# Minus the row maxima written into the scores' banks by ScalarE and VectorE instead of by a TensorE product

## The diff under test

The products with `pick` stay in a unit's first step (b = 0). For the other seven, TensorE makes the repeated maxima once per unit in the `rows` banks (`repeat_max`, in the fourth section of the unit before), VectorE copies them to SBUF (`neg_rep`), and the scores' banks are filled from there ahead of the three products, which add to what they find: in even steps ScalarE fills both heads, in odd steps ScalarE one head and VectorE the other. The row product that follows the repeat waits until the copy is out of the bank. Left out of the diff are the declarations of four semaphores.

```diff
@@ -300,6 +300,7 @@
         half_max = sb("half_max", [P, 2, 2, QB_U, 2])
         row_max = sb("row_max", [P, 2, C])
         neg_max = sb("neg_max", [P, 2, HALF], F32R)
+        neg_rep = sb("neg_rep", [P, 2, HALF])
         v_keys = sb("v_keys", [P, 2, BLK, HEADS * C])
         prob = sb("prob", [P, RING, 2, HALF])
         sums = sb("sums", [P, 2, 2, HALF])
@@ -385,6 +390,11 @@
         def projected(p, group, n):
 
             return p * 4 * GROUPS + group * 4 + n
+
+        def filled(p, t):
+
+            u, b = divmod(p * SLOTS + t, STEPS_U)
+            return u * (STEPS_U - 1) + b, u * (STEPS_U // 2) + (b + 1) // 2
 
         def unit_of(d):
 
@@ -467,6 +477,17 @@
                     act.activation(prob[:, t % RING, :, :], scores[t % 2][:, :, :], ACT.Exp,
                                    scale=float(C) ** -0.5).then_inc(s_exp, 1)
 
+                def fill(p, t):
+
+                    u, b = divmod(p * SLOTS + t, STEPS_U)
+                    if b == 0:
+                        return
+                    if b == 1:
+                        act.wait_ge(s_rep_in, u + 1)
+                    wait(act, s_exp, p * SLOTS + t - 1)
+                    heads = slice(0, 1 if b % 2 else 2)
+                    act.activation(scores[t % 2][:, heads, :], neg_rep[:, heads, :], ACT.Copy).then_inc(s_fill_act, 1)
+
                 def high(p, at, use):
 
                     kind, group, half = use
@@ -513,6 +534,9 @@
                         for t in (2 * sec, 2 * sec + 1):
                             probabilities(p, prev, t)
                         project(p, at, projected_in(sec, prev, more))
+                        for t in (2 * sec + 2, 2 * sec + 3):
+                            if t < SLOTS or more:
+                                fill(p, t)
                         if s == 0 and (u > 0 or prev):
                             leave(p, u - 1)
                         if ("sum", u - 1) == closing_in(sec, prev, more):
@@ -541,6 +565,7 @@
                 plain("q", 1)
                 for i in range(4):
                     values(0, START, ("v", 1, i))
+                fill(0, 1)
                 bodies(act, body)
                 leave(PAIRS - 1, UNITS - 1)
                 reciprocals(PAIRS - 1, LAST, UNITS - 1)
@@ -582,6 +607,15 @@
                                       ps[:, 0:P].unsqueeze(1).broadcast_to([P, QB_U, P]),
                                       k.const("neg_diag").rearrange("r (j q) -> r j q", j=QB_U),
                                       ALU.mult).then_inc(s_free, 1)
+
+                def keep_rep(u):
+                    dve.wait_ge(s_rep, u + 1)
+                    dve.tensor_copy(neg_rep[:, :, :], rows_ps[:, :, :]).then_inc(s_rep_in, 1)
+                    dve.wait_ge(s_rep_in, u + 1)
+
+                def fill(p, t):
+                    wait(dve, s_exp, p * SLOTS + t - 1)
+                    dve.tensor_copy(scores[t % 2][:, 1, :], neg_rep[:, 1, :]).then_inc(s_fill_dve, 1)
 
                 def scale_unit(p, at, d):
                     m, g, half = unit_of(d)
@@ -623,8 +657,12 @@
                                 row_maximum(p + 1, r - SLOTS)
                             if i == 0 and s == SUM_AT + 1 and (u > 0 or prev):
                                 scale_unit(p, at, u - 1)
+                        if s == SEC_U - 1 and (u + 1 < UNITS or more):
+                            keep_rep(p * UNITS + u + 1)
                         if made is not None and made[0] in ("k", "q"):
                             low(p, at, made)
+                        if 2 * sec + 3 < SLOTS or more:
+                            fill(p, 2 * sec + 3)
                         if made is not None and made[0] == "fold":
                             residual(p, p - made[1], at, made[1], made)
                         if sec in COND_IN and more:
@@ -716,6 +754,8 @@
                     row_maximum(0, r)
                     if r == STEPS_U - 1:
                         max_rows(0, START, 0)
+                keep_rep(0)
+                fill(0, 1)
                 bodies(dve, body)
                 scale_unit(PAIRS - 1, LAST, UNITS - 1)
                 add_groups(PAIRS - 1, UNITS - 1)
@@ -775,12 +815,23 @@
                         pe.wait_ge(s_hi, projected(p, group, 3 + half))
                     ahead = 1 if p == 0 and r < STEPS_U else 0
                     wait(pe, s_rows_free, p * SLOTS + r - ahead)
+                    if i == 2:
+                        wait(pe, s_rep_in, p * UNITS + u)
                     start = half * HALF + j * P
                     for x in range(2):
                         rows = head_rows(x)
                         mm = pe.matmul(rows_at(p, r)[:, x, :], q_hi[rows, group % 2, start:start + P],
                                        k_hi[rows, group % 2, half_cols(kh)], start=True, stop=True)
                     mm.then_inc(s_rows, 1)
+
+                def repeat_max(p, at, u):
+
+                    pe.wait_ge(s_free, p * per_body + at["mt", u] + 1)
+                    pe.wait_ge(s_rows_free, min(p * SLOTS + (u + 1) * STEPS_U + 2, PAIRS * SLOTS) if at is not START else ROWS_AHEAD)
+                    for x in range(2):
+                        rows = head_rows(x)
+                        mm = pe.matmul(rows_ps[:, x, :], pick[rows, :], neg_max[rows, u % 2, :], start=True, stop=True)
+                    mm.then_inc(s_rep, 1)
 
                 def key_scores(p, at, prev, t):
                     u, b = divmod(t, STEPS_U)
@@ -794,16 +845,23 @@
                         else:
                             pe.wait_ge(s_free, START["mt", 0] + 1)
 
-                    wait(pe, s_exp, p * SLOTS + t - 1)
                     g, keys, queries = group % 2, slice(b * P, (b + 1) * P), half_cols(half)
-                    for x in range(2):
-                        rows = head_rows(x)
-                        pe.matmul(scores[t % 2][:, x, :], pick[rows, :], neg_max[rows, u % 2, :], start=True, stop=False)
+                    if b == 0:
+                        wait(pe, s_exp, p * SLOTS + t - 1)
+                        for x in range(2):
+                            rows = head_rows(x)
+                            pe.matmul(scores[t % 2][:, x, :], pick[rows, :], neg_max[rows, u % 2, :], start=True, stop=False,
+                                      skip_group_check=True)
+                    else:
+                        by_act, by_dve = filled(p, t)
+                        pe.wait_ge(s_fill_act, by_act)
+                        if b % 2:
+                            pe.wait_ge(s_fill_dve, by_dve)
                     for left, right in ((k_hi, q_hi), (k_lo, q_hi), (k_hi, q_lo)):
                         for x in range(2):
                             rows = head_rows(x)
                             mm = pe.matmul(scores[t % 2][:, x, :], left[rows, g, keys], right[rows, g, queries],
-                                           start=False, stop=right is q_lo)
+                                           start=False, stop=right is q_lo, skip_group_check=True)
                     mm.then_inc(s_s, 1)
 
                 def with_values(p, t):
@@ -869,6 +927,9 @@
                         rows_ahead(p, t + 1, more)
                         make(p, at, projected_in(sec, prev, more))
                         for s in (t - PV_LAG, t + 1 - PV_LAG):
+                            u = sec // SEC_U + 1
+                            if s == t + 1 - PV_LAG and sec % SEC_U == SEC_U - 1 and (u < UNITS or more):
+                                repeat_max(p, at, u)
                             if s >= 0:
                                 with_values(p, s)
                             elif prev:
@@ -907,6 +968,7 @@
                         values(0, 0, START, ("v", 1, r - 1))
                     if r == STEPS_U - 1:
                         max_transposed(0, START, 0)
+                repeat_max(0, START, 0)
                 pe.wait_ge(s_tmp, 4)
                 bodies(pe, body)
                 for t in range(SLOTS - PV_LAG, SLOTS):
```

More of the change, by code:

```diff
@@ L356, in attention_phase @@
         s_olog = sem("s_olog")
+        s_rep = sem("s_rep")
+        s_rep_in = sem("s_rep_in")
+        s_fill_act = sem("s_fill_act")
+        s_fill_dve = sem("s_fill_dve")
         GN_FIRST, GN_REST = slice(0, 1), slice(1, PAIRS)
```

## The program it belongs to

```python
scale = np.float32(Cc) ** (-0.5)
def cross_attn(qx, kx, vx):
    wts = jnp.einsum('bechw,becij->behwij', qx, kx) * scale
    wts = wts.reshape(Bc // 2, HEADS, Hc, Wc, Hc * Wc)
    wts = jax.nn.softmax(wts, axis=-1)
    wts = wts.reshape(Bc // 2, HEADS, Hc, Wc, Hc, Wc)
    return jnp.einsum('behwij,becij->bechw', wts, vx)
h_a = cross_attn(q_a, k_b, v_b)
h_b = cross_attn(q_b, k_a, v_a)
```

## Baseline

| | |
|---|---|
| median of 3 runs | 2518.32 us (2517.84 to 2521.8) |
| the profiled execution | 2514.9 us |
| its span | 2512.9 us, granted clock 0.981 |
| PE busy | 2373.8 us (94%) |
| VectorE, ScalarE, GpSimd busy | 1625.3 (65%), 1297.1 (52%), 1769.0 us (70%) |
| products with `pick` (L801) | 1024 instructions, 202.2 us busy |
| row maxima (L570) | 508 instructions, 621.9 us busy |

### Its profile

The page is one execution under the profiler, slowest core; times in us unless marked ns, Lnnn a source line. Parts: engine busy times, 40 slices in busy tenths (PEclk is TensorE's granted clock), DMA queues, the critical chain, the costliest instruction groups (busy, mean ns, idle before and its releaser), DMA issues. The chain is left out here.

```text
span 2512.9 us, 50428 instructions
## 1 busy us (share of the span) xinstructions
PE 2373.8 (94%) x20744; PEld 1401.4 (56%) x20744; DVE 1625.3 (65%) x2114; ACT 1297.1 (52%) x2024; POOL 1769.0 (70%) x1095
## 2 busy tenths in 40 slices
PE   6989999999999999999999969999999999998698
PEld 3544545445444445454454447777777777777232
DVE  5776666666666766766666446766667666676477
ACT  3545555555555555455555536565665656654221
POOL 3767777777777777777777837777777777776132
PEclk9999999999999999999999979999999999999799
DMA  4000000000000000000000000000000000000021
GB/s 112 1 9 1 1 9 1 1 10 1 9 1 1 9 1 1 9 1 1 9 1 1 1 14 2 10 10 2 10 2 10 10 2 10 2 10 2 17 51 43
DMA packets 8788, 25.29 MB, mean 10 GB/s; under 512 B 1776, under 2 KB 1776, under 8 KB 8560
## 3 DMA queue, kind: packets, MB, share of 16 engines
q1 hardware_dynamic: 8272, 20.75, 3.4%
q10 hardware_dynamic: 288, 1.32, 0.2%
HBM read 11.57 MB, written 4.19 MB: 6 GB/s over the span
## 5 line engine op out<-in xcount | busy, mean ns | idle before, releaser
L436 POOL TENSOR_TENSOR sums<-sums,prob 128x1024 f32<-128x1024 f32 x384 | 921.2, 2399 | 259.7 <-ACT prob L467 228.9
L570 DVE TENSOR_REDUCE half_max<-rows 128x2 f32<-128x1024 f32 x508 | 621.9, 1224 | 360.4 <-PE rows L781 359.2
L467 ACT ACTIVATE prob<-scores 128x1024 f32<-128x1024 f32 x512 | 497.6, 1024 | 410.1 <-PE scores L805 403.0
L820 PE MATMUL o_acc<-prob,v_keys 128*64 128x512 f32 x2048 | 486.0, 595 | 0.0
L1667 POOL TENSOR_TENSOR da_mask<-consts,da_high 128x512 fp32r<-128x512 f32 x256 | 303.9, 1187 | 227.3 <-DVE da_low L1494 131.0
L1667 POOL TENSOR_TENSOR da_mask<-consts,da_low 128x512 fp32r<-128x512 f32 x256 | 294.7, 1151 | 0.0
L820 PEld LDWEIGHTS o_acc<-prob,v_keys 128*64 128x64 f32 x2048 | 142.1, 137 | 254.5 <-issue 227.9
L781 PE MATMUL rows<-k_hi,q_hi 64*128 64x512 f32 x1016 | 232.5, 454 | 21.1 <-DVE half_max L570 20.8
L781 PEld LDWEIGHTS rows<-k_hi,q_hi 64*128 64x128 f32 x1016 | 95.6, 184 | 211.9 <-issue 149.2
L436 POOL TENSOR_TENSOR sums<-prob 128x1024 f32<-128x1024 f32 x64 | 151.6, 2369 | 84.6 <-ACT prob L467 84.6
L1532 DVE TENSOR_TENSOR weights<-bank,g 128x512 f32<-128x512 f32 x256 | 159.3, 684 | 72.2 <-ACT bank L1406 69.5
(11 more groups left out here) (238 smaller groups left out, 3696.1 us busy)
## 6 DMA issues: line engine op xcount, KB each, us to landing
taps<-taps SPq DMA_DIRECT2D x16, 256.0 KB, 2.9
X<-in_x_dram SPq DMA_DIRECT2D x6, 512.0 KB, 11.5
h_cond<-in_L_conv_q_cond_dram SPq DMA_DIRECT2D x16, 128.0 KB, 2.7
x_swap<-X SPq DMA_DIRECT2D x16, 128.0 KB, 2.4
out_dram<-X SPq DMA_DIRECT2D x16, 128.0 KB, 2.4
out_dram<-y_swap SPq DMA_DIRECT2D x16, 128.0 KB, 2.4
X<-in_x_dram SPq DMA_DIRECT2D x4, 256.0 KB, 4.4
h_cond<-in_L_conv_k_a_cond_dram SPq DMA_DIRECT2D x8, 128.0 KB, 2.7
```

The source lines that it names most:

```text
L436: pool.tensor_tensor(sums[:, u % 2, :, :], so_far, prob[:, t % RING, :, :], ALU.add).then_inc(s_sum, 1)
L467: act.activation(prob[:, t % RING, :, :], scores[t % 2][:, :, :], ACT.Exp, scale=float(C) ** -0.5).then_inc(s_exp, 1)
L570: dve.tensor_reduce(half_max[:, u % 2, :, i // 2, i % 2], rows_at(p, r)[:, :, :], AX_X, ALU.max).then_inc(s_rows_free, 1)
L820: mm = pe.matmul(o_acc[head_rows(x), :], v_keys[:, 1 - m, b, h * C:(h + 1) * C], prob[:, t % RING, x, :], start=(b == 0), stop=(b == STEPS ...
```

## A guess before measuring

TensorE was taken to bound the attention: 84 us would go if nothing waited, but waits on VectorE around unit boundaries make each unit net 0.5 us slower, 32 us over 64 units, so 2548 us (2470 to 2600), slower 0.64.

## On the chip

Change in run time: +5.0%.

The changed kernel takes 2646.48 us (median of 4 runs, 2644.14 to 2647.61) against 2518.29 us: 1.0505 times as long, with a 95% interval of 1.0486 to 1.0523. That is 128 us slower, beyond the forecast range. The profiled execution has a span of 2645.3 us and a mean granted clock of 0.974, before 0.981.

What follows compares the result with a forecast made beforehand.

Steps and rivals of the forecast that it cites:

- the sum per unit: Per unit, 0.6 us gained in two undisturbed sections, 1.0 to 1.3 lost around the boundary: net 0.5 slower, 32 us over 64.
- TensorE bounds the attention, and a pair of products there costs 0.23 us: In the attention, TensorE runs without real pause; 448 steps at 0.23 us removed are 103 us, 64 repeat pairs add 19.
- The undisturbed second and third sections keep 0.6 us a unit of what is removed: Of 0.46 us removed ahead of a section's second row product about 0.3 is kept; 0.6 us per unit in two sections.
- The third section's fill delays the write of the maxima and costs 0.3 to 0.5 us: VectorE's odd half fill, about 0.6 us, delays the minus-maxima write and the next section's first row maximum, taking back 0.3 to 0.5.
- The fourth section grows from 5.24 to about 6.1 us, more without a projection: Repeat follows both row maxima, and the next unit's first row product waits for its 1.2 us copy: about 6.1 us, not 5.24.
- The next unit's first section loses 0.4 us: Behind the repeat's copy VectorE still has the low part (0.75 us) and the fill, delaying the next maximum: another 0.4 us.
- ScalarE's fills just fit: ScalarE's fills, 1.0 and 0.6 us by the exponential's length, just fit.
- The other side: VectorE's slack before the unit's boundary absorbs the copy, the boundary costs only half: about 2485 us; faster given 0.28.

## Review

### Why the prediction was right in sign and wrong in size

The forecast was 2548 us (2470 to 2600), slower; the change measured 2646, slower by 128 us where 30 had been forecast. The main cause is a chain through VectorE: TensorE's row products wait for VectorE's row maxima and for its copy of the repeated maxima out of the same banks (98.7 us of waiting, 17.5 before), and what the change puts into VectorE's queue lengthens it. Step by step, each added to the one before, by the ratios to the kernel before, with 2518 us as 100%: removing the products alone gave back 1.07%, 27 us; the repeat without its copy cost 1.22%, 31 us; the copy and what waits for it 2.73%, 69 us; the fills 2.17%, 55 us, some of it the clock (below). Together 128 us.

The step that failed is the sum per unit (two heads, 512 queries). It set 0.6 us gained in the second and third sections against 1.0 to 1.3 lost around the unit's boundary, that is in its fourth section and the next unit's first. Gained were 0.10, and lost were 2.2 (17.66 us an image pair of 8 units). The first miss is 0.5 x 64 = 32 us, the second about 1.1 x 64 = 70 us; more than half of the second stands in three sections in which VectorE has other work, which the sum left out, the falls of the clock there included. That the kernel would be slower, and mostly by the waits of the row products, was forecast rightly; the size was not.

- **TensorE bounds the attention, and a pair of products there costs 0.23 us: right, but the next limit was close.** With the products removed and the row maxima cut to a quarter, the kernel took 2408.4 us (ratio 0.957), and an ordinary section lost 0.47 us, both of its pairs of products. With the products removed and the maxima left whole it took 2487.6 us: only 27 of the 103 us (448 steps at 0.23) came back.
- **The undisturbed second and third sections keep 0.6 us a unit of what is removed: wrong in size, and this hid 0.5 us a unit, 32 us.** They kept 0.10 (per image pair of 8 units, 1.40 us gained in the second sections and 0.59 lost in the third). The forecast saw the second row product wait for the first maximum, but it took the rest of the section as unchanged. The second and third sections of one unit in the timeline of the changed kernel show more:

```profile
828.05 0.50 PE L823 MATMUL rows<-k_hi,q_hi 64*128 64x512 f32 x2
828.13 0.69 DVE L618 COPY scores<-neg_rep 128x512 f32<-128x512 f32 x1
...
828.74 1.22 DVE L595 TENSOR_REDUCE half_max<-rows 128x2 f32<-128x1024 f32 x1
...
830.01 0.51 PE L823 MATMUL rows<-k_hi,q_hi 64*128 64x512 f32 x2
...
830.44 1.08 PE L799 MATMUL wide<-h_cond,attention_weights 128*64 128x512 f32 x4
...
835.91 0.68 DVE L628 TENSOR_TENSOR o_new<-o_raw,wide 128x512 f32<-128x512 f32 x1
836.05 0.49 PE L823 MATMUL rows<-k_hi,q_hi 64*128 64x512 f32 x2
...
836.70 1.08 PE L799 MATMUL wide<-h_cond,attention_weights 128*64 128x512 f32 x4 [0.15 <-DVEq L630]
```

  The fill at 828.13 pushes the maximum, so that the second row product starts 1.96 us in (1.82 where nothing was filled); after that halt the projection follows 0.43 us behind it, where 0.33 us was usual. In the third section the projection waits for the `wide` bank until VectorE's scaling (835.91 to 836.59) gives it free: a second wait behind the first, which the forecast had not priced. With the products removed and nothing added the third sections gained nothing either (42.84 us an image pair against 42.72).
- **The third section's fill delays the write of the maxima and costs 0.3 to 0.5 us: too much.** In the units whose third section has a low part, the fourth section's second row product starts 2.14 us in with the fill and 2.00 without, 0.14 us; in most others the fill moves nothing (2.00 either way).
- **The fourth section grows from 5.24 to about 6.1 us, more without a projection: right, a little low.** It measured 6.35 and 6.21 us with a projection, and 5.81 instead of 4.37 without.
- **The next unit's first section loses 0.4 us: too little.** Ordinary ones lost 0.58 to 0.67, and the third unit's, ahead of which VectorE's queue has neither a low part nor other such work, gained 0.22; the mean over an image pair is 6.84 / 8 = 0.86.
- **Not in the sum at all: VectorE's other work in that queue.** Adding two head groups (1.1 to 2.1 us), normalising the next image pair (2.4 us) and the residual (1.5 us) stand ahead of row maxima, with the largest loss in units 5 to 7 of an image pair. Four sections there lost 2.72 + 0.94 + 3.01 + 1.36 = 8.0 of an image pair's 16.9 us, by medians that hold the clock's falls too; at the upper clock it is 1.02 + 0.94 + 2.45 + 1.36 = 5.8. The sum had been made from one ordinary unit and multiplied by 64.
- **ScalarE's fills just fit: right.** Without them the kernel took 2641.9 us, ratio 1.0508 against 1.0505.
- **The other side, about 2485 us if VectorE's slack absorbs the copy and the boundary costs half: wrong.** By the forecast's own terms half the boundary leaves a gain of about 0.05 us a unit, so about 2515 us and not 2485. And the copy with its wait costs 69 us, 69 / 64 = 1.1 us a unit in the mean. With the copy put back into the kernel that makes the repeat and nothing else, an ordinary boundary did absorb nearly half of the 1.23 us (the first unit's fourth section grew by 0.48 us and the second unit's first by 0.22), but where VectorE's other work stands behind the copy, the first section alone grew by 0.9 to 1.84.

A smaller share is the clock. In the fifth unit's first section of one image pair of the changed kernel TensorE waited 1.67 us for a maximum, and the granted clock of the next stretches was 0.81 and 0.56 of full speed, which is partly or nearly all the lower level of 1.2 GHz; matmuls took 1.50 and 3.22 us for 1.08 and 1.89. The timeline and then the windows (start and end; span; busy times by engine; the third number from the end is the clock):

```profile
726.27 0.50 PE L823 MATMUL rows<-k_hi,q_hi 64*128 64x512 f32 x2 [1.67 <-DVE half_max L595]
726.70 1.50 PE L799 MATMUL wide<-h_cond,attention_weights 128*64 128x512 f32 x4
...
727.98 3.22 PE L878 MATMUL o_acc<-prob,v_keys 128*64 128x512 f32 x8
```
```profile
726.00:728.00 2.00, 1.73 (x8) 0.59 (x10) 1.40 (x2) 0.00 (x0) 2.00 (x1) 0.81 0.00 0
728.00:731.00 3.00, 3.00 (x10) 0.71 (x6) 1.49 (x3) 2.12 (x3) 0.32 (x1) 0.56 0.00 0
```

The clock did not fall in every image pair, although the wait is the same, and so the trace prices the fall. Here are whole sections, the fifth unit's first with and without a fall, then the sixth unit's fourth with and without:

```profile
722.00:730.70 8.70, 6.64 (x32) 2.96 (x30) 6.86 (x7) 4.67 (x6) 4.75 (x3) 0.80 0.00 1
914.00:921.00 7.00, 5.03 (x30) 2.56 (x30) 5.79 (x6) 3.92 (x5) 4.68 (x2) 1.00 0.01 2
571.60:581.60 10.00, 7.73 (x36) 2.75 (x34) 6.62 (x7) 1.94 (x2) 7.07 (x3) 0.83 0.00 1
765.70:774.10 8.40, 5.68 (x32) 2.29 (x31) 6.64 (x7) 2.04 (x3) 6.45 (x3) 1.00 0.00 0
```

The fifth unit's first section took 8.64 to 8.66 us instead of 6.94 in four image pairs, the sixth unit's fourth 9.5 to 10.03 instead of 8.4 in four. That is about 12 us of the 128, an estimate from these differences in the one execution that was traced. With the repeat and its copy and without the fills, the granted clock was 1.00 in the attention from 200 us on, so this share lies in the 55 us of the fills. Each of these eight falls stands right behind TensorE's long wait in that section (1.67 us above, 2.3 in the sixth unit's fourth); why only some of these waits are followed by one, no run shows.

### What to carry to other kernels

Work taken off the busiest engine is worth its time only as far as the next product does not already wait for something else: look how late the releasing instruction ends, and count every instruction that stands ahead of it in its engine's queue, not the engine's busy share (VectorE was busy for 70% of the span and yet set the pace). A bank that one engine fills and another empties is costly to lend to a third use in the same order of work: here the copy out of it, 1.23 us long, cost 0.7 us at an ordinary boundary and 1.1 in the mean. And a sum from one ordinary stretch needs a look at the stretches that carry extra work on the engine one is about to load.

### What the runs showed of the hardware that was not expected

VectorE's normalising of 64x1024 elements, SBUF to SBUF, took 1096 ns in the mean before and 2381 ns after; its addition of two head groups went the other way, 2263 to 1660 ns. Before and then after, by line, with the mean in ns behind the busy time:

```profile
L601 DVE TENSOR_TENSOR acc<-acc,o_new 128x512 f32<-128x512 f32 x31 | 70.2, 2263 | 0.1
L552 DVE TENSOR_SCALAR h_cond<-X,gn_a,gn_b 64x1024 f32<-64x1024 f32 x14 | 15.3, 1096 | 0.2
```
```profile
L635 DVE TENSOR_TENSOR acc<-acc,o_new 128x512 f32<-128x512 f32 x31 | 51.5, 1660 | 0.0
L577 DVE TENSOR_SCALAR h_cond<-X,gn_a,gn_b 64x1024 f32<-64x1024 f32 x14 | 33.3, 2381 | 0.2
```

The work is the same; what moved is when it meets GpSimd's sums. In the timeline of after, a normalising beside GpSimd's sums, and an addition of head groups once they are over:

```profile
758.95 2.38 POOL L446 TENSOR_TENSOR sums<-sums,prob 128x1024 f32<-128x1024 f32 x1
759.29 2.58 DVE L577 TENSOR_SCALAR h_cond<-X,gn_a,gn_b 64x1024 f32<-64x1024 f32 x1
```
```profile
1580.51 0.69 DVE L635 TENSOR_TENSOR acc<-acc,o_new 128x512 f32<-128x512 f32 x1
```

The normalising starts 0.34 us into GpSimd's addition and ends 0.54 us after it, at 761.87, as if it had stood still for most of that time; ahead of GpSimd's sums, at the start of the kernel, two of them took 1.65 us together, and the addition of head groups, once the sums are over, takes 0.69 us. The Trainium skill, "SBUF — State Buffer", section "SBUF: two separate sides", says that VectorE and GpSimd share one pair of ports, which a GpSimd operation, or a VectorE operation in a mode that uses two ports or with two inputs in SBUF, holds for its whole instruction if it starts first, while the other is blocked; this trace agrees, with the 2.58 us above. VectorE's reductions out of PSUM kept their length beside GpSimd's sums, 1224 ns in the mean before and 1223 after.
